# A DLRM tower in one program: table splits over PSUM, dense features loaded transposed, and more selections in front of the pair transposes and of layer 1

## The chip, the cores and the metric

The kernel runs on one core of a Trainium2 chip. The time is that of one execution on the device in microseconds (us). The engines are TensorE (PE: matrix products and transposes), VectorE (DVE), ScalarE (ACT), GpSimd (POOL) and SyncE (SP, which only issues DMAs here). Each runs its own list of instructions in order, and they wait for each other on semaphores.

## The reference, cut to what matters

```python
# ids (2048, 26); 26 tables of 1000 to 125000 rows x 128; dense (2048, 128)
combined = concat([dense[:, None, :], e], axis=1)          # (2048, 27, 128), e[:, f] = tbl_f[ids[:, f]]
inter = einsum('bfd,bgd->bfg', combined, combined)         # 27 x 27 per row
z = concat([dense, inter[:, iu, ju]], axis=1)              # the 351 pairs above the diagonal
h = concat([z, dense], axis=1)                             # (2048, 607)
h = maximum(h @ W_top1 + b_top1, 0)                        # 512
h = maximum(h @ W_top2 + b_top2, 0)                        # 256
y = h @ W_top3                                             # (2048, 1)
```

## The kernel before, in words

The batch of 2048 is worked in 8 blocks n of 256 rows, each of two tiles t of 128. `X` holds, for the block in work, 27 columns (feature 0 is the dense one) of 128 x 256 values, with the 128 dimensions on the partitions.

**Columns of X come in three ways.** Nine small tables (`KEPT`; seven of 8 chunks of 125 rows, two of 10) stay in SBUF: DVE writes one-hot masks of 125 x 256 (`mask`, line 609) into a ring of 24, and PE multiplies each chunk with its mask, once with `table_hi` (L744) and once with `table_lo` (L745); the sum is the column ("a selection", `select(n, j)`, 16 or 20 products). A selection waits for four masks at a time (`STEP`). ACT copies each finished selection to `X` (L451). The other 17 tables are gathered by POOL with indirect DMAs (L379, 17 for each tile, 272 in all) into `rows`, which has three slots; PE transposes them in five groups of a tile (`transposes`, L766), and ACT or DVE copies a group into `X` (L387, L570). The dense column is loaded by SP into the same `rows` and is the first of the four columns of group 0.

**Splits.** Products run on values that are rounded to the short form `fp32r`, so every operand is a rounded part (`hi`, by ACT) and a rest (`lo`, by DVE, L573). A kept table is split once, at the start: ACT rounds `raw` to `table_hi` (L431), DVE subtracts it in one instruction (`split_table(j)`), in front of the table's first masks. `table_hi` and `raw` both lie in SBUF.

**After X.** PE forms the products of all columns of a row (`gram`, L781, one small product for each batch row) in four units u of four quarters q. DVE folds them into `pairs` (26 transposes, L641, "the folds"). PE transposes `pairs` (`pair_transposes`, L792, which waits for the last fold), ACT rounds the result (L474), DVE takes the rest (`pairs_T_rest`, L573), and PE runs layer 1 in four parts m (12 products each, L798), each followed by `h1_out` on ACT (L480) and `h1_rest` on DVE (L665); layer 2 waits for all four `h1_rest`; then layer 3.

**The order is written by hand.** The layers of block n - 1 run inside block n. On PE, block n begins with the selections 2 and 3 (0 and 1 ran in the block before), then the pair transposes, selection 4, part 0 of layer 1, selection 5, part 1, selection 6, transposes of group 0, part 2, and so on. On DVE it begins with the 26 folds, three masks, `pairs_T_rest`, and then masks with the four `h1_rest` between them. In the last block four groups of `last_dense` products (three each) stand behind the last gram, and run while DVE folds. The trace has two records for each gram instruction (4096 for 2048).

**The end of block 0.** ACT rounds the weights (`split_weights`) and copies tile 1's five groups behind that.

## Time and profile before

| what | value |
|---|---|
| time, median of 3 runs | 376.73 us (375.38 to 379.59) |
| the profiled execution's own time | 375.78 us |
| its span on the core | 374.0 us |
| PE busy | 343.7 us, 92% of the span |
| DVE busy | 302.1 us, 81% |
| POOL busy | 263.8 us, 71% |
| ACT busy | 177.6 us, 48% |
| mean granted clock of PE | 0.991 |

"Busy" is the time in which an engine had an instruction in work; on PE the instructions overlap, so that the distance of two starts tells more than one duration. "Idle before" is the pause in front of an instruction, and the releaser is what ended it. "issue" stands for a pause that no semaphore explains. POOL's 272 issues have 80.5 us of such pauses of 0.3 us between them.

### The profile page before, as it was taken

To read this page: it belongs to the slowest core of one execution; us is meant where nothing else is said; L and a number is where in the kernel's file an instruction comes from. 1 tells how busy PE (TensorE), PEld (TensorE's weight loads), DVE (VectorE), ACT (ScalarE), POOL (GpSimd) and SP (SyncE) were. 2 spreads that over 40 slices of the span, in tenths; PEclk is the share of its full clock that TensorE was granted. 3 is DMA by queue.
4 is the path that set the end of the run, shared out by engine and by line. 5 is a ranking of instruction groups with operands and counts; after the bars stand their busy time and mean duration, and the time that the engine had idled before them with its cause. 6 is when DMAs were issued, how large, how long until landed. Compare 5 with 4: busy or idle time off the path is not lost.

```text
span 374.0 us, 14497 instructions
## 1 busy us (share of the span) xinstructions
PE 343.7 (92%) x6276; PEld 312.1 (83%) x6276; DVE 302.1 (81%) x935; ACT 177.6 (48%) x293; POOL 263.8 (71%) x276
## 2 busy tenths in 40 slices
PE   2798869999989999999999999899999999999957
PEld 1797758998789978999789977799789987999746
DVE  1889788997889959998799959899589968994461
ACT  5489882444434542544534542444523543354403
POOL 5888777777777777777777777777777777777200
PEclk9999969999999999999999999999999999999999
DMA  7997653243332433243332433133332332122100
GB/s 160 257 259 195 164 126 80 56 114 85 87 87 58 105 93 90 51 106 94 85 88 59 102 102 83 51 93 93 80 107 57 85 88 80 53 56 53 31 4 0
DMA packets 20391, 34.74 MB, mean 93 GB/s; under 512 B 7651, under 2 KB 10357, under 8 KB 20328
## 3 DMA queue, kind: packets, MB, share of 16 engines
q0 software_dynamic: 8704, 17.84, 21.5%
q1 hardware_dynamic: 11624, 15.98, 14.6%
q8 instruction: 49, 0.80, 0.9%
q14 instruction: 14, 0.11, 0.1%
HBM read 33.79 MB, written 0.01 MB: 90 GB/s over the span
## 4 chain that ended last, share of the span: by engine, by line
PE 76%; SPq 9%; DVE 5%; DMA 3%; ACT 3%; issue 3%; ACTq 0%
PE ps L798 17%; PE ps L744 17%; PE ps L745 15%; PE ps L781 13%; PE ps L766 9%; DVE pairs L641 4%; DMA w1p<-in_b 3%; SPq L332 3%; SPq L313 2%; SPq L338 2%; PE ps L792 2%; PE ps L832 2%; ACT X L387 1%; PE ps L846 1%; DVE pairs L655 1%
## 5 line engine op out<-in xcount | busy, mean ns | idle before, releaser
L379 POOL DMA_INDIRECT rows<-in_tbl,idx x272 | 263.6, 969 | 84.9 <-issue 80.5
L609 DVE TENSOR_SCALAR onehot<-ps 125x256 fp32r<-125x256 f32 x590 | 200.7, 416 | 0.2 <-DVEq L596 0.2
L744 PE MATMUL ps<-onehot,table_hi 125*128 125x256 f32 x608 | 159.4, 298 | 6.0 <-DVE onehot L609 4.2
L745 PE MATMUL ps<-onehot,table_lo 125*128 125x256 f32 x608 | 153.3, 288 | 0.0
L744 PEld LDWEIGHTS ps<-onehot,table_hi 125*128 125x128 f32 x608 | 118.9, 196 | 12.9 <-issue 11.7
L745 PEld LDWEIGHTS ps<-onehot,table_lo 125*128 125x128 f32 x608 | 119.5, 196 | 0.0
L451 ACT COPY X<-ps 128x256 f32<-128x256 f32 x72 | 48.5, 697 | 96.9 <-PE ps L745 64.3
L781 PE MATMUL ps<-X 128*32 128x26 f32 x4096 | 58.6, 195 | 9.0 <-issue 5.9
L781 PEld LDWEIGHTS ps<-X 128*32 128x32 f32 x4096 | 46.3, 111 | 24.3 <-issue 15.2
L570 DVE COPY X<-ps 128x512 f32<-128x512 f32 x28 | 33.5, 1196 | 39.4 <-PE ps L766 39.4
L387 ACT COPY X<-ps 128x384 f32<-128x384 f32 (+1 forms) x52 | 54.6, 1055 | 13.1 <-PE ps L766 12.7
L766 PE MATMUL ps<-ident,rows 128*128 128x128 f32 x288 | 46.1, 283 | 4.9 <-ACT X L387 4.6
L766 PEld LDWEIGHTS ps<-ident,rows 128*128 128x128 f32 x288 | 32.6, 143 | 6.8 <-issue 5.0
L641 DVE STREAM_TRANSPOSE pairs<-ps 128x64 f32<-128x64 f32 x182 | 27.4, 222 | 7.1 <-PE ps L781 6.9
L391 ACT ACTIVATE ps<-ids_i,shift 125x512 f32<-125x512 int32 (+1 forms) x37 | 22.8, 631 | 15.9 <-DVE onehot L609 15.9
L798 PE MATMUL ps<-pairs_T_hi,w1p_hi 123*128 123x256 f32 (+1 forms) x84 | 23.8, 283 | 0.0
L798 PE MATMUL ps<-pairs_T_lo,w1p_hi 123*128 123x256 f32 (+1 forms) x84 | 23.6, 281 | 0.0
L798 PE MATMUL ps<-pairs_T_hi,w1p_lo 123*128 123x256 f32 (+1 forms) x84 | 23.6, 281 | 0.0
L480 ACT ACTIVATE h_hi<-ps 128x256 fp32r<-128x256 f32 x32 | 12.3, 385 | 21.9 <-PE ps L798 18.5
L488 ACT ACTIVATE h<-ps,b_sb 128x256 f32<-128x256 f32 x16 | 7.6, 473 | 27.3 <-PE ps L798 25.0
L798 PE MATMUL ps<-h_hi,w_hi 128*128 128x256 f32 x56 | 19.2, 344 | 0.0
L573 DVE TENSOR_TENSOR table_lo<-raw,table_hi 125x1024 fp32r<-125x1024 f32 (+1 forms) x9 | 11.5, 1282 | 9.4 <-ACT table_hi L431 9.3
(60 smaller groups left out, 296.2 us busy)
## 6 DMA issues: line engine op xcount, KB each, us to landing
ids_i<-in_ids_kept SPq DMA_DIRECT2D x31, 250.0 KB
rows<-in_tbl,idx POOLq DMA_INDIRECT x272
raw<-in_tbl SPq DMA_DIRECT2D x7, 448.0 KB
raw<-in_tbl SPq DMA_DIRECT2D x2, 560.0 KB
rows<-in_dense SPq DMA_DIRECT2D x16, 64.0 KB
w1d<-in_w SPq DMA_DIRECT2D x2, 256.0 KB, 10.5
w_raw<-in_w SPq DMA_DIRECT2D x1, 512.0 KB, 14.1
w1p<-in_w SPq DMA_DIRECT2D x2, 246.0 KB
```

Source lines behind the costliest of these rows:

```text
L379: nc.gpsimd.indirect_dma_start(out=rows[:, t % SLOTS, GATHERED.index(col), :], out_offset=None, in_=tables[col - 1], in_offset=bass.Indire ...
L387: return nc.scalar.copy(dst, src)
L391: return nc.scalar.activation(dst, src, func, bias=shift[0:ROWS_P, at_c:at_c + 1])
L451: nc.scalar.copy(X[:, :, 1 + KEPT[j]], selected(j)).then_inc(s_sel_out, 1)
L570: return nc.vector.tensor_copy(dst, src)
L609: nc.vector.tensor_scalar(onehot[0:ROWS_P, q % RING, :], ps[0:ROWS_P, ID_BANKS[i // 2 % 2], half], float(c), None, ALU.is_equal).then_inc( ...
L641: nc.vector.transpose(pairs[:, :, a:a + 32], src).then_inc(s_fold, 1)
L744: nc.tensor.matmul(selected(j), table_hi[0:ROWS_P, AT[f] + c, :], hot, start=c == 0, stop=False)
L745: nc.tensor.matmul(selected(j), table_lo[0:ROWS_P, AT[f] + c, :], hot, start=False, stop=c == last_c).then_inc(s_used, 1)
L766: last = nc.tensor.transpose(ps[:, TR_BANKS[t % 2][g], j * TILE:(j + 1) * TILE], rows[:, t % SLOTS, GATHERED.index(col), :], ident[:, :])
L781: last = nc.tensor.matmul(ps[32 * s:32 * s + 32, GRAM_BANKS[u], j * COLS:(j + 1) * COLS], X_flat[:, a:a + 32], X[:, b, 0:COLS], start=True ...
L798: last = nc.tensor.matmul(dst, w, x, start=s, stop=e)
```

## The change

Five things change together.

1. **Table splits over PSUM.** Each kept table's split is cut in parts of up to 4 chunks (`PARTS`, 20 in all). PE multiplies a part of `table_hi` by a rounded identity (`copy_part`), which copies it to PSUM bank 7; DVE subtracts that copy (`split_part`). Part k + 1 is copied only when DVE is done with part k. DVE makes three masks behind each part, and POOL's third tile waits for all copies. Tile 0's transposes use bank 4 alone.
2. **The dense features** come transposed from the host and are loaded by block (8 loads of 128 x 256 in place of 16 of 128 x 128). ACT copies them to `X` (`dense_to_X`), and their rounded part and rest are taken from the load itself. Group 0 has three columns, and PE has 16 transposes fewer.
3. **Order of the blocks.** PE runs two and a half selections in front of the pair transposes and one and a half behind them (selection 5 is the one more) in front of layer 1; ACT and DVE follow.
4. **End of block 0.** The copies of tile 1's groups go in front of the splits of the weights on ACT, and two selections' masks in front of them on DVE.
5. **Last block.** The `last_dense` products stand between the grams of that block; DVE's order at the end holds the same instructions, with the dense rest earlier.

```diff
-GROUPS = [[0, 6, 12, 18], [1, 5, 9, 13], [10, 15, 20], [11, 16, 21, 26], [22, 23, 24]]
+SPLIT_CHUNKS = 4
+PARTS = [(i, c, min(c + SPLIT_CHUNKS, CHUNKS[f])) for i, f in enumerate(KEPT) for c in range(0, CHUNKS[f], SPLIT_CHUNKS)]
+
+
+GROUPS = [[6, 12, 18], [1, 5, 9, 13], [10, 15, 20], [11, 16, 21, 26], [22, 23, 24]]
...
+TR_BANKS_FIRST = [4, 4, 4, 4, 4]
+HI_BANK = 7
...
+            def load_dense(n):
+                sp.dma_start(dense_sb[:, n % 2, :], dense_T_v[n]).then_inc(s_dense[n % 2], 16)
...
+            sp.dma_start(ident[:, :], identity).then_inc(s_ident, 16)
...
+                if n + 2 < BLOCKS:
+
+                    sp.wait_ge(s_dT_lo, n + 1)
+                    load_dense(n + 2)
...
+                    pool.wait_ge(s_hi_copy, len(PARTS))
...
+            def dense_to_X(n):
+
+                act.wait_ge(s_dense[n % 2], 16 * (n // 2 + 1))
+                nc.scalar.copy(X[:, :, 0], dense_sb[:, n % 2, :])
...
+                nc.scalar.copy(dense_T_hi[:, :], dense_sb[:, n % 2, :]).then_inc(s_dT_hi, 1)
...
+            act.wait_ge(s_ident, 16)
+            nc.scalar.copy(ident_r[:, :], ident[:, :]).then_inc(s_ident_r, 1)
...
+                        if j == 3:
+                            dense_to_X(0)
...
                     row_numbers(PE_PAIRS + 1)
+                    groups_out(1, 0, 1, 2, 3, 4)
                     split_weights()
-                    groups_out(1, 0, 1, 2, 3, 4)
...
                     select_out(n, 4)
-                    h1_out(n - 1, 0, M1_BANKS[0])
                     if odd:
                         row_numbers(pair + 1)
                     select_out(n, 5)
-                    h1_out(n - 1, 1, M1_BANKS[1])
+                    h1_out(n - 1, 0, M1_BANKS[0])
                     if not odd:
                         row_numbers(pair + 1)
                     select_out(n, 6)
+                    h1_out(n - 1, 1, M1_BANKS[1])
...
+                    dense_to_X(n)
+                    dense_T_out(n)
...
-            def split_table(i):
-                dve.wait_ge(s_hi, i + 1)
-                a, b = AT[KEPT[i]], AT[KEPT[i]] + CHUNKS[KEPT[i]]
-                minus(table_lo[0:ROWS_P, a:b], raw[i][0:ROWS_P], table_hi[0:ROWS_P, a:b]).then_inc(s_lo, 1)
+            def split_part(i, c0, c1):
+
+                dve.wait_ge(s_hi_copy, PARTS.index((i, c0, c1)) + 1)
+                a = AT[KEPT[i]]
+                rounded = ps[0:ROWS_P, HI_BANK, 0:(c1 - c0) * DIM].rearrange("p (c d) -> p c d", d=DIM)
+                nc.vector.tensor_tensor(table_lo[0:ROWS_P, a + c0:a + c1], raw[i][0:ROWS_P, c0:c1], rounded,
+                                        ALU.subtract).then_inc(s_lo, 1)
...
-                        split_table(j)
-                        masks(0, j)
+                        parts = [part for part in PARTS if part[0] == j]
+                        for k, part in enumerate(parts):
+                            split_part(*part)
+                            masks(0, j, 3 * k, 3 * k + 3)
...
-                    masks(n, 5, 0, 3)
+                    masks(n, 5, 0, 5)
                     pairs_T_rest(n - 1)
-                    masks(n, 5, 3)
+                    masks(n, 5, 5)
                     masks(n, 6)
                     h1_rest(n - 1, 0, M1_BANKS[0])
-                    masks(n, 7)
+                    masks(n, 7, 0, 6)
                     h1_rest(n - 1, 1, M1_BANKS[1])
+                    masks(n, 7, 6)
...
+                masks(n, NS + 1)
+                if n:
+                    dense_T_rest(n)
+                    groups_out(2 * n + 1, 1, 3)
+                masks(n, NS + 2)
                 if n == 0:
                     split_weights()
-                masks(n, NS + 1)
-                if n:
-                    groups_out(2 * n + 1, 1, 3)
-                masks(n, NS + 2)
-                if n == BLOCKS - 1:
-                    for i in range(COLS):
-                        last_fold(0, i)
-                dense_T_rest(n)
+                    dense_T_rest(n)
                 masks(n, NS + 3)
                 masks(n, NS + 4)
-            for i in range(COLS):
-                last_fold(1, i)
+            for t in range(2):
+                for i in range(COLS):
+                    last_fold(t, i)
...
+            def copy_part(k):
+
+                i, c0, c1 = PARTS[k]
+                a = AT[KEPT[i]]
+                pe.wait_ge(s_hi, i + 1)
+                if k:
+                    pe.wait_ge(s_lo, k)
+                nc.tensor.matmul(ps[0:ROWS_P, HI_BANK, 0:(c1 - c0) * DIM], ident_r[0:ROWS_P, 0:ROWS_P],
+                                 table_hi[0:ROWS_P, a + c0:a + c1].rearrange("p c d -> p (c d)"),
+                                 start=True, stop=True).then_inc(s_hi_copy, 1)
...
-            for k in range(2):
-                first_row_numbers(k)
+            first_row_numbers(0)
+            pe.wait_ge(s_ident_r, 1)
+            copy_part(0)
+            first_row_numbers(1)
+            copy_part(1)
+            copy_part(2)
+            copied = 3
...
-                        select(0, j)
+                        for half in range(2):
+
+                            while copied < parts_of(j + 1):
+                                copy_part(copied)
+                                copied += 1
+                            select(0, j, half, 2)
+                            if copied < len(PARTS):
+                                copy_part(copied)
+                                copied += 1
...
                     select(n, 2)
                     select(n, 3)
+                    select(n, 4, 0, 2)
                     pair_transposes(n - 1)
-                    select(n, 4)
+                    select(n, 4, 1, 2)
+                    select(n, 5)
                     layer1(n - 1, 0)
-                    select(n, 5)
+                    select(n, 6)
                     layer1(n - 1, 1)
-                    select(n, 6)
...
                 transposes(t + 1, 2)
+                if not more:
+                    last_dense(n, 0)
                 gram(n, 1, 2)
                 transposes(t + 1, 3)
+                if not more:
+                    last_dense(n, 1)
                 gram(n, 1, 3)
                 transposes(t + 1, 4)
                 if n:
@@ -938,14 +985,19 @@
                 gram(n, 2, 1)
                 if more:
                     select(n + 1, 1, 0, 2)
+                else:
+                    last_dense(n, 3)
                 gram(n, 2, 2)
                 if more:
                     select(n + 1, 1, 1, 2)
                 gram(n, 2, 3)
+                if not more:
+
+                    pe.wait_ge(s_y, n)
+                    last_dense(n, 2)
                 for q in range(4):
                     gram(n, 3, q)
             last = BLOCKS - 1
-            last_dense(last, 0, M1)
```

How the lists read now, in three places. `onehot` are masks (on DVE) or their use (on PE), `raw` and `table_lo` belong to the kept tables. **DVE, the start**, before:

```order
L573 TENSOR_TENSOR table_lo<-raw_75,table_hi 125x1024 [waits s_hi]
L609 TENSOR_SCALAR onehot<-ps 125x256 [waits s_idp_pe]
L609 TENSOR_SCALAR onehot<-ps 125x256 x5
L573 TENSOR_TENSOR table_lo<-raw_76,table_hi 125x1024 [waits s_hi]
L609 TENSOR_SCALAR onehot<-ps 125x256 x6
L573 TENSOR_TENSOR table_lo<-raw_77,table_hi 125x1024 [waits s_hi]
```

and now:

```order
L597 TENSOR_TENSOR table_lo<-raw_76,ps 125x512 [waits s_hi_copy]
L629 TENSOR_SCALAR onehot<-ps 125x256 [waits s_idp_pe]
L629 TENSOR_SCALAR onehot<-ps 125x256 x2
L597 TENSOR_TENSOR table_lo<-raw_76,ps 125x512 [waits s_hi_copy]
L629 TENSOR_SCALAR onehot<-ps 125x256 x3
L597 TENSOR_TENSOR table_lo<-raw_77,ps 125x512 [waits s_hi_copy]
L629 TENSOR_SCALAR onehot<-ps 125x256 x3
L597 TENSOR_TENSOR table_lo<-raw_77,ps 125x512 [waits s_hi_copy]
```

One subtraction of 1024 columns has become two of 512, each with its own wait for a copy from PE, and the second stands behind three masks.

**PE, the first selections**, now (before, all eight products of `first_r` stood in a row and the selection followed):

```order
L752 MATMUL ps<-table_hi,ident_r 125x512 [waits s_hi,s_ident_r]
L740 MATMUL ps<-first_r,pick_r 125x256 x4
L752 MATMUL ps<-table_hi,ident_r 125x512 [waits s_lo,s_hi] x2
L777 MATMUL ps<-onehot,table_hi 128x256 [waits s_hot,s_lo]
L778 MATMUL ps<-onehot,table_lo 128x256
```

Three copies stand in front of the first selection; the third one, of the pair in the last row, needs the rounded part of the second table.

**DVE, an inner block, from the folds to the last rest of layer 1**, before:

```order
L641 STREAM_TRANSPOSE pairs<-ps 128x2x32 [waits s_fold] x24
L609 TENSOR_SCALAR onehot<-ps 125x256 [waits s_used] x3
L573 TENSOR_TENSOR pairs_T_lo<-ps,pairs_T_hi 123x256 [waits s_pt_hi] x2
L573 TENSOR_TENSOR pairs_T_lo<-ps,pairs_T_hi 105x256 [waits s_pt_hi]
L609 TENSOR_SCALAR onehot<-ps 125x256 [waits s_used] x5
L609 TENSOR_SCALAR onehot<-ps 125x256 [waits s_used,s_idp]
L609 TENSOR_SCALAR onehot<-ps 125x256 [waits s_used] x7
L665 SCALAR_TENSOR_TENSOR h_lo<-ps,h_hi 128x256 [waits s_h1_hi]
L609 TENSOR_SCALAR onehot<-ps 125x256 [waits s_used] x10
L665 SCALAR_TENSOR_TENSOR h_lo<-ps,h_hi 128x256 [waits s_h1_hi]
L609 TENSOR_SCALAR onehot<-ps 125x256 [waits s_used,s_idp]
L609 TENSOR_SCALAR onehot<-ps 125x256 [waits s_used] x9
```

and now:

```order
L661 STREAM_TRANSPOSE pairs<-ps 128x2x32 [waits s_fold] x24
L629 TENSOR_SCALAR onehot<-ps 125x256 [waits s_used] x5
L590 TENSOR_TENSOR pairs_T_lo<-ps,pairs_T_hi 123x256 [waits s_pt_hi] x2
L590 TENSOR_TENSOR pairs_T_lo<-ps,pairs_T_hi 105x256 [waits s_pt_hi]
L629 TENSOR_SCALAR onehot<-ps 125x256 [waits s_used] x3
L629 TENSOR_SCALAR onehot<-ps 125x256 [waits s_used,s_idp]
L629 TENSOR_SCALAR onehot<-ps 125x256 [waits s_used] x7
L685 SCALAR_TENSOR_TENSOR h_lo<-ps,h_hi 128x256 [waits s_h1_hi]
L629 TENSOR_SCALAR onehot<-ps 125x256 [waits s_used] x6
L685 SCALAR_TENSOR_TENSOR h_lo<-ps,h_hi 128x256 [waits s_h1_hi]
L629 TENSOR_SCALAR onehot<-ps 125x256 [waits s_used] x4
L629 TENSOR_SCALAR onehot<-ps 125x256 [waits s_used,s_idp]
```

`pairs_T_rest` has two masks more in front of it, and the second `h_lo` (rest of layer 1, part 1) stands behind 6 masks of its table and not behind 10. On PE the same stretch goes from pair transposes, 16 products, layer 1 to 8 products, pair transposes, 24 products, layer 1.

## Rows read from the trace of the kernel before

**Rows 1.** The page, part 1: busy us, share of the span and instructions of each engine.

```profile
PE 343.7 (92%) x6276; PEld 312.1 (83%) x6276; DVE 302.1 (81%) x935; ACT 177.6 (48%) x293; POOL 263.8 (71%) x276
```

**Rows 2.** The waits of PE, whole span: us in total, times, longest us.

```profile
PE ps L781 <- issue: 5.9, 6, 2.2
...
PE ps L766 <- ACT X L387: 4.6, 5, 2.6
...
PE ps L792 <- DVE pairs L641: 1.1, 4, 0.3
```

**Rows 3.** Order of time, ACT, the start: start us, us, what [idle before <-releaser].

```profile
11.22 1.04 ACT L431 CAST table_hi<-raw 125x1024 fp32r<-125x1024 f32 x1 [1.92 <-DMA raw<-in_tbl]
...
20.23 0.67 ACT L451 COPY X<-ps 128x256 f32<-128x256 f32 x1 [2.60 <-PE ps L745]
```

**Rows 4.** Order of time, DVE, the start.

```profile
23.12 1.22 DVE L573 TENSOR_TENSOR table_lo<-raw,table_hi 125x1024 fp32r<-125x1024 f32 x1 [1.36 <-ACT table_hi L431]
...
38.09 5.39 DVE L609 TENSOR_SCALAR onehot<-ps 125x256 fp32r<-125x256 f32 x16
...
47.83 1.90 DVE L573 TENSOR_TENSOR w1p_lo<-w1p,w1p_hi 123x512 fp32r<-123x512 f32 x3 [3.75 <-ACT w1p_hi L438]
...
64.65 3.96 DVE L641 STREAM_TRANSPOSE pairs<-ps 128x64 f32<-128x64 f32 x26 [0.94 <-PE ps L781]
```

**Rows 5.** Order of time, PE, first selection and the end of block 0.

```profile
10.63 0.55 PE L744 MATMUL ps<-onehot,table_hi 125*128 125x256 f32 x1 [3.54 <-DVE onehot L609]
...
13.97 0.41 PE L745 MATMUL ps<-onehot,table_lo 125*128 125x256 f32 x1
...
51.53 0.88 PE L766 MATMUL ps<-ident,rows 128*128 128x128 f32 x3 [2.63 <-ACT X L387]
```

**Rows 6.** Order of time, POOL: an issue beside a table split and the last issue.

```profile
15.89 1.57 POOL L379 DMA_INDIRECT rows<-in_tbl,idx  x1 [0.30 <-issue]
...
348.01 0.94 POOL L379 DMA_INDIRECT rows<-in_tbl,idx  x1 [0.30 <-issue]
```

**Rows 7.** Order of time, PE, block 5: selection, transposes of pairs, layer 1, layer 2.

```profile
235.45 0.37 PE L744 MATMUL ps<-onehot,table_hi 125*128 125x256 f32 x1
...
239.55 0.92 PE L792 MATMUL ps<-ident,pairs 128*123 128x128 f32 x6
...
242.22 0.28 PE L798 MATMUL ps<-dense_T_hi,w1s_hi 128*128 128x256 f32 x1
...
258.43 0.37 PE L798 MATMUL ps<-h_hi,w_hi 128*128 128x256 f32 x1
```

**Rows 8.** Order of time, DVE, block 5.

```profile
239.42 1.05 DVE L609 TENSOR_SCALAR onehot<-ps 125x256 fp32r<-125x256 f32 x3
...
240.48 1.09 DVE L573 TENSOR_TENSOR pairs_T_lo<-ps,pairs_T_hi 123x256 fp32r<-123x256 f32 x3
...
241.48 4.39 DVE L609 TENSOR_SCALAR onehot<-ps 125x256 fp32r<-125x256 f32 x13
...
253.85 1.22 DVE L570 COPY X<-ps 128x512 f32<-128x512 f32 x1 [0.69 <-PE ps L766]
...
257.89 0.41 DVE L665 SCALAR_TENSOR_TENSOR h_lo<-ps,h_hi 128x256 fp32r<-128x256 f32 x1
```

**Rows 9.** Order of time, ACT, block 5: first part of layer 1.

```profile
243.84 0.39 ACT L480 ACTIVATE h_hi<-ps 128x256 fp32r<-128x256 f32 x1 [0.73 <-PE ps L798]
```

**Rows 10.** Order of time, PE, the end of the program.

```profile
352.29 0.55 PE L766 MATMUL ps<-ident,rows 128*128 128x128 f32 x3
...
358.90 0.39 PE L798 MATMUL ps<-dense_T_hi,w1s_hi 128*128 128x256 f32 x1
...
362.55 0.92 PE L792 MATMUL ps<-ident,pairs 128*123 128x128 f32 x6 [1.96 <-DVE pairs L655]
```

**Rows 11.** Stretches of one us: us, busy by engine, PEclk, DMA share, GB/s.

```profile
50.00:51.00 1.00, 0.00 (x0) 0.00 (x0) 0.99 (x2) 1.00 (x2) 1.00 (x1) 0.72 0.67 152
...
57.00:58.00 1.00, 1.00 (x37) 0.89 (x37) 1.00 (x4) 0.07 (x1) 0.69 (x2) 0.86 0.05 16
```

77 lines of the change are left out of this document (31 added, 46 removed).

## The prediction

> **What bounds the kernel now.** I read the totals first: PE is busy for 92% of the span [rows 1], so the reader should expect other engines to matter only where PE waits. The list of its waits says how little that is [rows 2]: 5.9 us of pauses that no semaphore explains, all in the grams, 4.6 us for ACT's copies, of which 2.6 in one place, and 1.1 us for the folds in front of the pair transposes. Then I followed the engines in order of time through three stretches: the start, where DVE and ACT set the pace [rows 3, 4]; block 5 as a pattern for the inner blocks, where PE runs nearly without a pause and DVE's chain of rests ends just ahead of layer 2 [rows 7 to 9]; and the end [rows 10]. POOL issues gathers without ever being held up, and its last one leaves at 348.01 [rows 6], 4.3 us ahead of the transposes that need it, at 352.29 [rows 10].
>
> The sum is made against the profiled execution's own 375.78 us (span 374.0), which lies 0.95 us under the median of 376.73; one per cent, about what a measurement can tell, is 3.8 us.
>
> **Part 1, the start: -0.2 us.** Before, PE's first selection begins at 10.63 [rows 5]. Now three copies stand ahead, and the third needs the second table's rounded part: ACT began that at 11.22 and took 1.04 [rows 3]. One more load is issued ahead of the tables, which I put at 0.4; so the copy runs at 12.7 and the selection starts at about 13.2, 2.6 us later. PE is in its slow stretch there: 16 products from 10.63 to 13.97 are 0.22 us each [rows 5]. Some of the delay goes, since before PE also waited for masks; I put ACT's first copy to X at 22, where it was 20.23 and had waited 2.60 for PE [rows 3]. Behind it in ACT's list is the rounding for which DVE waited 1.36 us until 23.12 [rows 4]; a mask round and a rounding later DVE starts this table at 25.8, 2.7 us late. From there DVE was busy without a pause. Two subtractions of 512 columns for one of 1024 cost one more start each, some 0.06 us, 0.4 in all, so the masks of the first selection of block 1 end at 46.5 and not at 43.4 (38.09 + 5.39 [rows 4]).
>
> This is paid back before the folds. Between 43.4 and the folds at 64.65 DVE lost 3.75 and 0.94 us in waits [rows 4], which leaves 16.6 us of work. With masks in front of the weights' splits and tile 1's copies earlier, I count waits of 0.4 (row numbers) and 1.0 (ACT's rounding): 46.5 + 16.6 + 1.4 = 64.5. Where the first stall goes, DVE is late next: PE's 2.63 us wait for ACT at 51.53 [rows 5] vanishes, but PE then waits for the folds. Bounds: -1.5 if PE gets its fast clock earlier, +2.5 if the copies hold DVE in each table. The 20 copies themselves cost PE some 0.25 us each when fast, beside DVE's work of over 3 us a table; if DVE were not the slower one there, they would cost 5 us. The third tile's gathers wait for the last copy at about 42; 34 issues at 1.25 bring POOL there at 45, so that wait is free.
>
> **Part 2, blocks 1 to 7: +5.6 us.** Take block 5 [rows 7, 8, 9], with its first selection at 235.45 as zero. Before: pair transposes at 4.10, layer 1 at 6.77, layer 2 at 22.98. DVE begins masks at 3.97, the pairs' rests at 5.03 and the last rest of layer 1 at 22.44; that rest ends 0.13 before layer 2 starts, so layer 2 is already tied to it.
>
> Now PE runs 40 products first, where 32 and the change of operands took 4.10, so 0.12 each: pair transposes at 4.10 + 8 x 0.12 = 5.06. The rests came 0.93 after the transposes (240.48 - 239.55), so at 5.99. DVE's five masks of 0.34 end at 5.66: idle 0.33. The rests take 1.00 (to 241.48), three masks follow, the last done at 8.1. PE wants these for the second half of selection 5 at 7.75 (5.06, 0.67 for the transposes, 16 products and a change): it stands for 0.5 us, and layer 1 starts at 9.25. ACT rounds its first part 1.62 later (243.84 - 242.22) in 0.39; DVE could take the rest at 11.30 and is free at 10.67: idle 0.63. Part 1 of layer 1 comes after 12 and 16 products (1.42 + 1.92) at 12.59, its rest at 14.64; DVE, after one rest and six masks, is free at 13.64: idle 1.0. Idle in sum 1.96, where before it was 0.69 [rows 8] and some 0.05. The instructions up to the last rest are the same, so that rest, and layer 2 with it, starts **1.2 us later**. Nothing behind it takes this back: from layer 2 on PE goes through as before.
>
> In two blocks the folds were late before (the list has 0.3 as the longest, [rows 2]), and the half selection covers that: 0.9 there. Block 7 makes no masks for a next block and pays only PE's 0.5. That is 4 x 1.2 + 2 x 0.9 + 0.5 = 7.1. Back come one transpose less in each block's second tile, 7 x 0.1, and narrower copies by ACT (three columns for four) where PE had waited for them: outside the 2.6 the list holds 2.0 us in four waits [rows 2], of which I give back 3 x 0.25. Net 5.6. Bounds: -2.0 in sum if no mask is ever late, +8.5 if nothing comes back and block 7 pays fully. The added ACT work (a copy to X of about 0.7 and a rounding of about 0.4 a block) lies in ACT's idle half; if that cover were gone, group 2's copy would hold PE by up to 1 us a block.
>
> **Part 3, the last block: +0.5 us.** The four `last_dense` groups ran from 358.90 [rows 10] beside the folds and cost nothing. Now they lie in the gram stretch: four times three products and a change of operands, 0.45 each, 1.8 us as the upper bound. Against this, PE had its longest pause of 2.2 us in that stretch [rows 2], which the interleaving can fill; lower bound -0.3. I take 0.5, nearer to the pause, because it recurs wherever grams run long.
>
> **Part 4, PE's clock at the end: +1.5 us.** With `last_dense` gone from there, PE is idle from the last gram to the pair transposes: 362.55 - 358.90 = 3.65 us, where it was 1.96 [rows 10]. In the start a pause of 2.63 us [rows 5] brought the granted clock from full (2.4 GHz) to half (1.2 GHz): it reads 0.72 from 50 to 51 and 0.86 from 57 to 58 [rows 11], so the slow level held for some 5.8 us of work after 51.53. At 0.22 against 0.12 us a product 5.8 us lose 2.6; a pause of 1.96 lost nothing. Between 0 and 2.6 I take 1.5, nearer to the price, since the pause is longer than the one that cost it. The Trainium skill, TensorE: Matmul & The Clock Gate, section "What's actually happening", says that the clock is gated to 1.2 GHz when PE has been idle and passes fully once it has been busy; with that rule alone the sum would take the full 2.6, and by the end stretch of this trace, 0.
>
> **Sum:** 375.8 - 0.2 + 5.6 + 0.5 + 1.5 = **383.2 us**, slower by 1.7% of the median.
>
> **Rivals.**
>
> *The masks come in time (22%).* If DVE is faster to the three masks than I count, or PE later, the blocks only gain: -2.0. Sum 375.8 - 0.2 - 2.0 + 0.5 + 1.5 = 375.6. For it: PE alone bounds these blocks now. Against it: the arithmetic of [rows 7, 8], where the idle pieces come from the order of the lists.
>
> *The gathers are the hidden pace, and the kernel gets faster (12%).* An issue beside a table split takes 1.57 us, one without 0.94 [rows 6]; eight of the 272 between 12.89 and 37.74 are so stretched, 5.2 us together. The changed split reads one operand from PSUM, and the pairs' rests, which also do, never stretch an issue. If the 4.3 us between the last issue and its transposes are all latency, PE follows POOL's pace, and the whole gain arrives: 375.8 - 5.2 = 370.6, the blocks' stalls hiding in that wait. It decides where an issue plus its landing takes over 4 us. Against it: the list of waits has none of PE for a gather. The Trainium skill, SBUF — State Buffer, section "SBUF: two separate sides", has DVE instructions with two SBUF inputs take a port pair that GpSimd shares, as an exclusive lock; the stretched issues agree with it.
>
> *The start is slower too (14%).* PE idles some 2.5 us before the first pair transposes, like the 2.63 above, and the slow level falls on block 1: +2, and the start's own +2.5 from its bound, less the 1.5 that then may not come at the end: 383.2 + 3.0 = 386.2.
>
> **How the numbers follow.** The forecast has 50%, two per cent are for the rest. Its own range is 379.5 to 386.5, from the parts' bounds; a twelfth of it lies within 1% of 376.7. The 80% range is 374 to 387: it takes in the masks in time and most of the slow start, and leaves out the gathers' case. Slower by over 1% (above 380.5): 0.46 + 0.14 = 0.60. Within 1%: 0.04 + 0.20 + 0.02 = 0.26. Faster: 0.12 + 0.02 = 0.14.
>
> **What would show it.** Part 1: first selection near 13.2, DVE's folds of block 0 starting near 64.5, no pause of PE for ACT near 51. Part 2: in a block, a wait of PE for masks (about 0.5) in selection 5, waits of DVE for ACT's rounding (about 0.6 and 1.0) ahead of the first two rests of layer 1, layer 2 at about 24.2 from the first selection. Part 3: the pause in the last grams shorter. Part 4: a granted clock of 0.5 behind a pause of over 3 us near the end. POOL's issues in the start should all read 0.94, and the last leave near 343. I would be wrong if DVE's idle pieces are absent, if layer 2 stays at 23.0, or if PE turns out to wait for rows.

## The result, and the profile after

The changed kernel takes 386.94 us (median of 4 runs, 385.32 to 388.03), the kernel before 376.73 (375.38 to 379.59). Ratios leave out the few executions that took over 1.5% more than the fastest of their kernel. The ratio is 1.0261, 95% interval [1.0217, 1.0306]: slower, by some 10 us. The profiled execution took 386.45 us, with a span of 384.6 us against 374.0. The work is the same: PE has 6280 instructions for 6276, and DVE's busy time is 301.0 us for 302.1. PE's busy time rose all the same, from 343.7 to 349.6 us, part of it at the lower clock, and its idle time from 30.3 to 35.0 us [rows 1]. So in these two executions the loss is waiting and clock. Over more executions it is waiting: the mean granted clock is 0.973 to 0.987 in the changed kernel's four, 0.981 on average, and 0.979, 0.981 and 0.983 on average in the executions of the kernel before that the experiments were compared with. The 0.991 of the profiled one before is above every one of those 66 (0.964 to 0.986), which matters for the end of the program. From the page of the changed kernel, busy time, clock and chain:

```profile
PE 349.6 (91%) x6280; PEld 314.1 (82%) x6280; DVE 301.0 (78%) x946; ACT 176.5 (46%) x302; POOL 257.9 (67%) x276
...
PEclk9999999899999999999999999999999999999959
...
PE 52%; DVE 26%; issue 3%; ACT 2%; DVEq 0%
```

PE has 76% of the chain before and 52% now, DVE 5% and now 26%. Cutting the span at the first layer-3 matmul of each block gives three stretches: the start (to layer 3 of block 0, 97.37 before, 101.90 now), six periods (255.40, 258.28) and the end (layer 3 of block 6 to that of block 7, 18.18, 21.44): +4.5, +2.9, +3.3.

**The start.** DVE's waits ahead of its subtractions, in the changed kernel for a copy (L752) on PE and before for ACT's rounding (us in total, times, longest):

```profile
DVE table_lo L597 <- PE ps L752: 13.9, 10, 8.1
...
DVE table_lo L573 <- ACT table_hi L431: 9.3, 3, 6.8
```

The longest of each is the first, for a table to be there at all. Behind it DVE waits 5.8 us in nine places now, and waited 2.5 us in two before.

In order of time on PE, around tile 0's second group of transposes, the following copy, and the last two pieces (start us, us, what, [idle before]):

```profile
32.82 0.63 PE L796 MATMUL ps<-ident,rows 128*128 128x128 f32 x4 [1.77 <-ACT X L397]
...
34.24 0.40 PE L752 MATMUL ps<-table_hi,ident_r 125*125 125x512 f32 x1
...
45.02 0.35 PE L752 MATMUL ps<-table_hi,ident_r 125*125 125x256 f32 x1 [0.70 <-DVE table_lo L597]
46.25 0.39 PE L777 MATMUL ps<-onehot,table_hi 125*128 125x256 f32 x1 [0.88 <-DVE table_lo L597]
```

The transposes wait for ACT to empty their single bank, the copy stands behind them, and DVE stands idle until it comes. The two longest of DVE's nine waits, 1.65 and 1.37 us, are of this kind. The same kernel on DVE:

```profile
34.67 0.69 DVE L597 TENSOR_TENSOR table_lo<-raw,ps 125x512 fp32r<-125x512 f32 x1 [1.65 <-PE ps L752]
...
42.59 0.69 DVE L597 TENSOR_TENSOR table_lo<-raw,ps 125x512 fp32r<-125x512 f32 x1 [1.37 <-PE ps L752]
...
46.12 3.39 DVE L629 TENSOR_SCALAR onehot<-ps 125x256 fp32r<-125x256 f32 x10
...
58.30 1.90 DVE L590 TENSOR_TENSOR w1p_lo<-w1p,w1p_hi 123x512 fp32r<-123x512 f32 x3 [2.17 <-ACT w1p_hi L448]
...
68.48 1.66 DVE L661 STREAM_TRANSPOSE pairs<-ps 128x64 f32<-128x64 f32 x11
```

The last row is the folds of block 0, at 64.65 before [rows 4]. The next rows are PE's pair transposes, and two stretches (us, busy by engine, PEclk, DMA share, GB/s): PE idles 2.52 us, and the granted clock is 0.50, the 1.2 GHz level, in the 3 us from 73. Before, the low clock lay around 52:54 instead, between the two rows of [rows 11].

```profile
72.47 0.82 PE L822 MATMUL ps<-ident,pairs 128*123 128x128 f32 x4 [2.52 <-DVE pairs L661]
```

```profile
50.00:54.00 4.00, 3.85 (x207) 3.01 (x197) 3.87 (x12) 2.57 (x4) 3.08 (x4) 1.00 0.75 109
73.00:76.00 3.00, 3.00 (x16) 3.00 (x15) 3.00 (x11) 1.61 (x5) 2.23 (x3) 0.50 0.17 44
```

**Block 5**, on DVE and PE of the changed kernel, to hold against [rows 7, 8]:

```profile
246.45 1.09 DVE L590 TENSOR_TENSOR pairs_T_lo<-ps,pairs_T_hi 123x256 fp32r<-123x256 f32 x3
247.46 3.73 DVE L629 TENSOR_SCALAR onehot<-ps 125x256 fp32r<-125x256 f32 x11
251.68 0.42 DVE L685 SCALAR_TENSOR_TENSOR h_lo<-ps,h_hi 128x256 fp32r<-128x256 f32 x1 [0.50 <-ACT h_hi L492]
252.02 2.07 DVE L629 TENSOR_SCALAR onehot<-ps 125x256 fp32r<-125x256 f32 x6
255.00 0.42 DVE L685 SCALAR_TENSOR_TENSOR h_lo<-ps,h_hi 128x256 fp32r<-128x256 f32 x1 [0.91 <-ACT h_hi L492]
```

```profile
248.59 0.38 PE L777 MATMUL ps<-onehot,table_hi 125*128 125x256 f32 x1 [0.23 <-DVE onehot L629]
...
264.46 0.39 PE L828 MATMUL ps<-h_hi,w_hi 128*128 128x256 f32 x1 [0.41 <-DVE h_lo L685]
```

DVE waits twice for ACT's rounding while the masks that could fill those pauses stand behind; it is late by that later, and PE waits for `h_lo` ahead of layer 2. Layer 2 comes 23.72 us after selection 2 (240.74), 22.98 before [rows 7].

**The end.** PE of the changed kernel, and four stretches:

```profile
366.28 1.02 PE L811 MATMUL ps<-X 128*32 128x26 f32 x66 [1.74 <-issue]
370.87 1.64 PE L822 MATMUL ps<-ident,pairs 128*123 128x128 f32 x6 [3.57 <-DVE pairs L675]
```

```profile
366.00:367.00 1.00, 0.72 (x61) 0.72 (x64) 0.00 (x0) 0.00 (x0) 0.00 (x0) 0.73 0.00 0
367.00:376.00 9.00, 5.43 (x45) 5.30 (x38) 4.72 (x29) 1.12 (x3) 0.00 (x0) 0.50 0.01 2
376.00:377.00 1.00, 1.00 (x8) 1.00 (x8) 0.19 (x1) 0.38 (x1) 0.00 (x0) 0.65 0.00 0
377.00:378.00 1.00, 1.00 (x11) 1.00 (x10) 0.51 (x2) 0.38 (x1) 0.00 (x0) 1.00 0.00 0
```

That is some 10 us at the low level. It begins in the microsecond from 366, right behind the 1.74 us pause in the grams and ahead of the pause of 3.57 us, and lasts through that one. Pair transposes to layer 2 take 7.67 us here and 5.31 in the profiled execution before [rows 10].

### The profile page after: what moved, and what is told of

Read it like the earlier page. It is cut to its first block, busy times and chain, and to the rows that moved or that the text cites. A ratio compares the mean times of both kernels' runs of the same rounds, so it can differ in the third digit from the quotient of the medians.

```text
span 384.6 us, 14525 instructions
## 1 busy us (share of the span) xinstructions
PE 349.6 (91%) x6280; PEld 314.1 (82%) x6280; DVE 301.0 (78%) x946; ACT 176.5 (46%) x302; POOL 257.9 (67%) x276
## 4 chain that ended last, share of the span: by engine, by line
PE 52%; DVE 26%; issue 3%; ACT 2%; DVEq 0%
DVE onehot L629 15%; PE ps L828 13%; PE ps L811 11%; PE ps L777 10%; PE ps L778 8%; DVE pairs L661 5%; PE ps L796 4%; PE ps L862 2%; DVE X L587 2%; PE ps L875 2%; DVE pairs_T_lo L590 1%; DVE h_lo L685 1%; PE ps L822 1%; ACT X L397 1%; DVE pairs L675 1%
## 5 line engine op out<-in xcount | busy, mean ns | idle before, releaser
L389 POOL DMA_INDIRECT rows<-in_tbl,idx x272 | 257.7, 947 | 85.7 <-issue 81.1
L778 PE MATMUL ps<-onehot,table_lo 125*128 125x256 f32 x608 | 151.6, 286 | 0.9 <-issue 0.9
L397 ACT COPY X<-ps 128x384 f32<-128x384 f32 (+1 forms) x52 | 49.7, 961 | 15.9 <-PE ps L796 15.4
L796 PE MATMUL ps<-ident,rows 128*128 128x128 f32 x272 | 43.4, 279 | 4.4 <-ACT X L397 3.8
L796 PEld LDWEIGHTS ps<-ident,rows 128*128 128x128 f32 x272 | 30.2, 140 | 6.8 <-issue 5.7
L685 DVE SCALAR_TENSOR_TENSOR h_lo<-ps,h_hi 128x256 fp32r<-128x256 f32 x32 | 13.5, 424 | 14.8 <-ACT h_hi L492 14.8
L597 DVE TENSOR_TENSOR table_lo<-raw,ps 125x512 fp32r<-125x512 f32 (+1 forms) x20 | 13.1, 657 | 14.0 <-PE ps L752 13.9
```

What stands on the lines that cost most here:

```text
L389: nc.gpsimd.indirect_dma_start(out=rows[:, t % SLOTS, GATHERED.index(col), :], out_offset=None, in_=tables[col - 1], in_offset=bass.Indire ...
L397: return nc.scalar.copy(dst, src)
L778: nc.tensor.matmul(selected(j), table_lo[0:ROWS_P, AT[f] + c, :], hot, start=False, stop=c == last_c).then_inc(s_used, 1)
L796: last = nc.tensor.transpose(ps[:, tr_bank(t, g), j * TILE:(j + 1) * TILE], rows[:, t % SLOTS, GATHERED.index(col), :], ident[:, :])
```

## The experiments

Twelve kernels ran. All are told by their ratio to the kernel before on the same chip, since that stood at medians of 376.73, 376.81, 378.29 and 378.02 us in the four comparisons. Each kernel's three stretches are from its one profiled execution, and the clock is not the same in each: in the start it was at 0.50 for most of 34 to 40 us in E5, E11 and E12 and of 31 to 37 in E7, and for none of that time in the others; E5 and E10 have such a stretch inside a period too.

| kernel | ratio [95%] | start | six periods | end |
|---|---|---|---|---|
| before | 1 | 97.37 | 255.40 | 18.18 |
| changed | 1.0261 [1.0217, 1.0306] | 101.90 | 258.28 | 21.44 |
| E1 splits undone | 1.0083 [1.0054, 1.0111] | 98.73 | 257.33 | 19.84 |
| E2 block order undone | 1.0093 [1.0062, 1.0124] | 102.94 | 253.90 | 19.50 |
| E3 last block undone | 1.0174 [1.0136, 1.0212] | 101.56 | 257.55 | 19.83 |
| E4 all three undone | 1.0034 [1.0006, 1.0062] | 99.86 | 252.96 | 19.83 |
| E5 changed, end filled | 1.0176 [1.0137, 1.0215] | 104.37 | 259.77 | 17.78 |
| E6 changed, masks moved | 1.0145 [1.0099, 1.0190] | 101.03 | 256.73 | 20.17 |
| E7 before, one bank | 0.9999 [0.9972, 1.0027] | 98.28 | 255.01 | 19.74 |
| E8 dense load alone | 1.0013 [0.9980, 1.0046] | 97.42 | 253.72 | 21.32 |
| E9 dense load, end filled | 1.0005 [0.9977, 1.0032] | 97.53 | 253.91 | 18.82 |
| E10 before, end filled | 0.9981 [0.9950, 1.0012] | 96.16 | 257.90 | 17.91 |
| E11 end of block 0 undone | 1.0128 [1.0077, 1.0179] | 101.21 | 258.90 | 19.52 |
| E12 dense load and splits | 0.9980 [0.9947, 1.0013] | 102.13 | 253.88 | 19.31 |

**E1, the splits undone.** PE's copies and `split_part` go; the old split, two banks, late identity come back.

```diff
-            split_part(*part)
-            masks(0, j, 3 * k, 3 * k + 3)
+        split_table(j)
+        masks(0, j)
```

> The changed kernel with its table parts split from SBUF again: no copies of rounded parts to PSUM, tile 0's transposes in their two banks, the identity loaded behind the dense transfer. The blocks' order and the last block stay changed. Theory A (costs of the three places add up: start about +4.5 us up to layer 3 of block 0, blocks 1 to 7 about +2.9, end about +3.3): layer 3 of block 0 starts near 97.5 instead of 101.9 and the kernel takes about 382.5 us, 1.015 of the kernel before. Theory B (the start's loss is the moved order of selection, not the copies): within 1 us of the changed kernel, about 386.5. Theory C (the gathers set the pace again once their issues are slowed by splits that read SBUF): 385 to 387, with gather-bound waits in the blocks.

It gained 1.8 points, more than theory A's 1.1. By trace the start is 3.2 us shorter, where A had 4.4, the periods 1.0 and the end 1.6 besides. Theory C is out for the blocks, but PE waits for a gather in the start:

```profile
51.41 0.90 PE L796 MATMUL ps<-ident,rows 128*128 128x128 f32 x3 [4.14 <-DMA rows<-in_tbl,idx]
```

The second tile's last gather is issued here by 50.62, in the changed kernel by 44.97, and there PE does not wait for rows.

**E2, the blocks' order undone.** PE's list, ACT's and DVE's of blocks 1 to 7 as before.

```diff
-    select(n, 4, 0, 2)
     pair_transposes(n - 1)
-    select(n, 4, 1, 2)
-    select(n, 5)
+    select(n, 4)
     layer1(n - 1, 0)
-    select(n, 6)
+    select(n, 5)
```

> The changed kernel with one part alone undone: in blocks 1 to 7 the selections, copies and masks stand around the pairs' transposes and layer 1 as in the kernel before. Theory A (the masks of selection 5 keep VectorE from the rests, 0.41 us a block from layer 3 to layer 3): 384.0 us, block periods back at a mean of 42.6 us, TensorE waiting less than 0.2 us a block on h_lo ahead of layer 2. Theory B (the period is set elsewhere, by the gathers or by a cycle of TensorE and ScalarE, and the moved order only shifts the waits): 386 to 387 us.

Theory A, and larger: the six periods fall by 4.4 us, to 1.5 less than before. So the order alone costs 0.73 us a block, and something else in the change had given part of it back. In its block 5 DVE no longer waits for ACT, and layer 2 waits for nothing:

```profile
245.08 4.39 DVE L629 TENSOR_SCALAR onehot<-ps 125x256 fp32r<-125x256 f32 x13
249.38 0.41 DVE L685 SCALAR_TENSOR_TENSOR h_lo<-ps,h_hi 128x256 fp32r<-128x256 f32 x1
249.72 3.40 DVE L629 TENSOR_SCALAR onehot<-ps 125x256 fp32r<-125x256 f32 x10
253.03 0.41 DVE L685 SCALAR_TENSOR_TENSOR h_lo<-ps,h_hi 128x256 fp32r<-128x256 f32 x1
```

**E3, the last block undone.** The four `last_dense` go back behind the grams.

```diff
-    last_dense(n, 0)
...
+    for m in range(M1):
+        last_dense(last, m)
     pair_transposes(last)
```

> The changed kernel with the last block's dense products of layer 1 back behind its grams. Theory A (the end lost 3.3 us: 0.9 because the grams end later, 2.35 because TensorE idles in the last folds, falls to its lower clock and does the pairs' transposes and layers 1 to 3 of the last block in part at it): 383.6 us, clock of TensorE never at 0.50 in the last 15 us, first layer-3 product of the last block 18.2 us after that of block 6. Theory B (the clock falls anyway, since TensorE still idles some 2 us): 386 us.

0.9 points were gained, as theory A's time had it, but not by its way: the clock still fell, and the end took 19.83 us, not 18.2. Theory A's "never at 0.50" failed. The end gives 1.6 us of the gain in the trace.

**E4, all three undone** (E1, E2 and E3 together).

> The changed kernel with all three of these undone: what is left of the change is the transposed load of the dense tile and the order at the end of block 0. Theory A (the three account for all of the loss): 376 us, 0.995 to 1.003 of the kernel before. Theory B (they overlap in part, or a loss lies in what is left): 378 to 380 us.

1.0034: between the theories, near A. The single gains (1.8, 1.7, 0.9 points) sum to 4.4 and together they give 2.3: the three losses are not independent. In the part that is left, DVE waits for the weights' rounding, which ACT now does behind tile 1's groups, and those behind a gather:

```profile
55.63 1.90 DVE L587 TENSOR_TENSOR w1p_lo<-w1p,w1p_hi 123x512 fp32r<-123x512 f32 x3 [7.43 <-ACT w1p_hi L447]
```

**E5, the end filled.** The last block's dense products stay in the grams, and are made twice more behind them.

```diff
+    for stop in (True, False):
+        for m in range(M1):
+            last_dense(last, m, stop)
     pair_transposes(last)
```

> The changed kernel, the last block's dense products still inside the grams, and behind the grams the same twelve products twice again (24 matmuls of 128x128x256, about 3 us at full clock), so that TensorE works through most of the last folds. Nothing else changes, the result neither. Theory A (the end of the changed kernel loses some 2.4 us since TensorE idles for 3.6 us and falls to the lower clock): the granted clock stays at 1.00 from the last grams to the end, the first layer-2 product comes 5.3 us behind the first pair transpose (7.67 in the changed kernel), and the time is 2 to 2.5 us less, 384.5. Theory B (the clock falls for another reason than the pause, as it also fell where the pause was 1.3 us): pairs to layer 2 stays at 6.7 or more and the time at 386 to 387.

Theory A, though the work on PE grew. The pair transposes (373.51) to layer 2 (378.83) take 5.32 us, and the clock holds in all of it:

```profile
373.51 0.92 PE L822 MATMUL ps<-ident,pairs 128*123 128x128 f32 x6 [0.57 <-DVE pairs L675]
...
378.83 0.28 PE L891 MATMUL ps<-h_hi,w_hi 128*128 128x256 f32 x1
```

```profile
369.00:375.00 6.00, 5.25 (x100) 4.80 (x100) 4.02 (x28) 0.92 (x3) 0.00 (x0) 1.00 0.01 3
```

The ratio fell by 0.85 points, some 3 us. (This profiled execution was the slowest of its four, 386.74 us. Its start was 2.5 us longer than the changed kernel's, with the same instructions up to there: the clock was low in it where the changed kernel's was not, and the wait at 45.02 there comes at 47.53 here.) The same stretch in the changed kernel, in E5 and in E12:

```profile
34.00:40.00 6.00, 5.62 (x39) 4.60 (x37) 4.83 (x12) 5.94 (x11) 4.72 (x5) 1.00 0.59 183
34.00:40.00 6.00, 6.00 (x26) 5.15 (x25) 2.81 (x7) 5.25 (x10) 4.63 (x5) 0.50 0.68 190
34.00:40.00 6.00, 6.00 (x28) 5.15 (x27) 2.54 (x6) 5.44 (x10) 4.67 (x5) 0.54 0.67 185
```

**E6, masks moved.** DVE's list only.

```diff
+    masks(n, 7, 0, 2)
     h1_rest(n - 1, 0, M1_BANKS[0])
-    masks(n, 7, 0, 6)
+    masks(n, 7, 2)
     h1_rest(n - 1, 1, M1_BANKS[1])
-    masks(n, 7, 6)
```

> The changed kernel with one list altered: in blocks 1 to 7 VectorE makes two masks of selection 7 ahead of the first rest of layer 1 and the other twelve ahead of the second rest, where the changed kernel has none and six, and eight behind. It puts masks into the times in which VectorE waits for ScalarE's rounding (0.50 and 0.91 us a block). Theory A (the loss in the blocks is that masks stand at the wrong places of VectorE's list): TensorE's 0.40 us wait for h_lo ahead of layer 2 goes, the block's period falls by 0.4 us, 384.5 us. Theory B (what costs is the order on TensorE and ScalarE, three selections ahead of layer 1, whichever order the masks have): 386 to 387.5 us, as undoing the order in full gave 380.65.

Theory A in kind, and 1.2 points where it had 0.6: the wait for `h_lo` ahead of layer 2 is gone, and PE's busy time between the first and last of the six periods' marks is 247.69 us instead of 249.23. The periods fall by 1.6 us, not 2.4; 2.8 us of the order's 4.4 stay. So the masks' place is part of the cost. The rest lies in PE's and ACT's lists or in the five masks ahead of the pairs' rests, which stayed; which of these was not tried.

**E7, one bank in the kernel before.**

```diff
+TR_FIRST = [4, 4, 4, 4, 4]
...
+    def tr_bank(t, g):
+        return TR_BANKS[t % 2][g] if t else TR_FIRST[g]
```

> The kernel before with one alteration: the five groups of transposes of tile 0 all go to one PSUM bank instead of two, as in the changed kernel, which needs the other bank for its copies. Each group then waits for ScalarE's copy of the group before. Theory A (this alone is a good part of the start's loss): TensorE waits at the third to fifth group, layer 3 of block 0 starts 1 to 2.5 us later than at 97.37, 378 to 379 us. Theory B (the one bank costs only because VectorE waits for the copies that stand behind the transposes in TensorE's row, which this kernel has not): less than 0.5 us, 376.7 to 377.2.

Theory B: PE waits 2.54 us for ACT at the second group, and no time is lost that the runs can show. The start of its trace is 0.9 us later. Its end tells something else:

```profile
358.96 0.57 PE L785 MATMUL ps<-X 128*32 128x26 f32 x43 [2.15 <-issue]
...
363.11 0.92 PE L796 MATMUL ps<-ident,pairs 128*123 128x128 f32 x6 [1.96 <-DVE pairs L659]
```

```profile
365.00:368.00 3.00, 3.00 (x16) 3.00 (x15) 0.12 (x1) 0.35 (x1) 0.00 (x0) 0.50 0.00 0
```

The same code as before, the same two pauses to the hundredth, 2.15 and 1.96 us [rows 10], and here the clock falls and the end takes 19.74 us.

**E8, the dense load alone.** E4 with the end of block 0 as before too (ACT's lines here, DVE's as in E11).

```diff
-    groups_out(1, 0, 1, 2, 3, 4)
     split_weights()
+    groups_out(1, 0, 1, 2, 3, 4)
```

> The kernel before with one part of the change alone: the dense tile comes transposed in one transfer a block, and dense_T and its rest are made from it in the middle of the block. The splits, the order of selections, the end of block 0 and the last block stand as before. Theory A (the dense load gains some 0.4 us a block, as the periods of the last experiment showed, 42.16 against 42.57, and the end of block 0 as changed loses 1 to 2.5): layer 3 of block 0 near 97.4, 374 us, 0.990 to 0.997 of the kernel before. Theory B (the gain in the periods is chance, or is given back at the end by the lower clock): 376 to 378 us.

The periods are 1.7 us shorter than before (PE busy 247.28 us in them instead of 248.68; the two dense transposes a block are gone), but the runs show 1.0013: theory B. The end took 21.32 us: grams with pauses of 2.83 and 2.25 us that no semaphore explains, and the clock at 0.50 from 358 to 363. From the pair transposes on the clock is full, 5.33 us to layer 2, so what this trace loses it loses in the grams.

**E9, the same with the end filled.**

```diff
-    for m in range(M1):
-        last_dense(last, m)
+    for stop in (True, False):
+        for m in range(M1):
+            last_dense(last, m, stop)
```

> The kernel before with the transposed dense load alone, and behind its last grams the last block's twelve dense products made twice instead of once, so that TensorE works through nearly all of the last folds. Its periods were 42.29 us in the trace of the same kernel without the second set (42.57 in the kernel before), and its end took 21.32 us from layer 3 to layer 3, most of it at the lower clock. Theory A (the clock is what the end loses; the blocks gain 1.7 us in all): first pair transpose to layer 2 5.3 us, end near 17.8 us, 0.990 to 0.996 of the kernel before. Theory B (the second set delays the pair transposes as much as the clock costs, or the gain of the periods is chance): 0.998 to 1.003.

Theory B, 1.0005. In the trace the filled stretch ran at full clock (pair transposes to layer 2 5.21 us), but the clock had fallen ahead of it, at the 2.15 us pause in the grams, and by the ratio nothing was won that the runs can show.

**E10, the kernel before, end filled.**

```diff
-    last_dense(last, 0, M1)
+    last_dense(last, 0, M1, True)
+    last_dense(last, 0, M1, False)
```

> The kernel before with one alteration: the last block's twelve dense products are made twice. In the profiled execution of the kernel before, the clock did not fall at the end (pair transposes to layer 2 in 5.31 us), though TensorE had paused 2.15 and 1.96 us; in four other kernels with pauses like these it did (6.6 to 6.9 us). Theory A (that execution was lucky, most executions of the kernel before lose about 1.5 us at the end): 0.995 to 0.998 of the kernel before. Theory B (the kernel before does not lose the clock): 0.999 to 1.003.

0.9981, an interval that holds both theories: not settled by the time. By trace it behaves as A says (5.31 us, end 17.91).

**E11, the end of block 0 undone.** ACT's list as in E8, and DVE's:

```diff
+    if n == 0:
+        split_weights()
     masks(n, NS + 1)
...
     masks(n, NS + 2)
     if n == 0:
-        split_weights()
         dense_T_rest(n)
```

> The changed kernel with the end of block 0 alone as before: ScalarE rounds the weights of layer 1 ahead of its copies of tile 1, and VectorE makes their rests ahead of the masks of the next selections. The trace of the changed kernel has VectorE waiting 2.17 us for w1p_hi at 56, and the folds of block 0 start at 68.48. Theory A (the moved rounding holds VectorE by that much): the wait for w1p_hi goes, folds start 1.5 to 2.2 us earlier, 385 us (0.6 % less than the changed kernel). Theory B (VectorE is late by its own work, so that it only waits elsewhere): 386.5 to 387.

1.3 points less, twice theory A's. DVE's wait of 2.17 us for `w1p_hi` goes (1.16 us of it comes back as a pause for no releaser), yet the folds start at 68.25, only 0.23 earlier. The low clock hides the rest: it lay at 0.55 in 34:40 here, and PE's wait for `table_lo` that the changed kernel has at 45.02 comes at 46.37. From that wait to the folds are 21.88 us instead of 23.46, the 1.6 us of theory A. PE then has less to wait for the pairs (0.49 us instead of 2.52), and the clock stays up (1.00 in 73:77, where the changed kernel has 0.50 in 73:76):

```profile
72.24 0.92 PE L823 MATMUL ps<-ident,pairs 128*123 128x128 f32 x6 [0.49 <-DVE pairs L661]
```

```profile
73.00:77.00 4.00, 3.20 (x27) 3.00 (x26) 4.00 (x13) 1.87 (x5) 3.08 (x4) 1.00 0.35 71
```

The start of its trace is 0.7 us shorter, 2.0 from that wait on, and the end 1.9, so part of the 1.3 points, some 5 us, is not explained by it.

**E12, dense load and splits**, against E8 the splits alone.

```diff
-    split_table(j)
-    masks(0, j)
+    for k, part in enumerate(parts):
+        split_part(*part)
+        masks(0, j, 3 * k, 3 * k + 3)
```

> The kernel before with the transposed dense load and the splits from PSUM copies (with tile 0's transposes in one bank and the identity loaded early), all else as before; against the kernel with the dense load alone (1.0013 of the kernel before, layer 3 of block 0 at 97.42) only the splits differ. Theory A (the copies, waiting for each other through VectorE and standing behind the transposes of tile 0, cost the start 3 us): layer 3 of block 0 at 100 to 101, folds of block 0 at 67 instead of 64.13, 1.008 to 1.012. Theory B (as forecast, the start gains or loses nothing by them; the loss arises only with the moved weights): 1.000 to 1.003.

Theory B by the runs: 0.998, where E8 has 1.0013. Theory A by the trace: start at 102.13, folds at 69.75. That execution took 380.14 us and the median of the kernel's ten was 377.36, so its start was a long one: like E5's it ran at the low clock in 34:40, which E8's did not. E8's profiled execution, 377.29 us, lies below its kernel's median of 379.40, so the two traces are from opposite sides. Even so all seven traces with the splits in PSUM have starts of 101.03 or more, and none of the other seven over 99.86. Part of it comes back, since PE stands for 0.8 us near 50 and not for 2 to 4, as in all kernels without the splits but E7: the clock is 1.00 in 50:54 in all seven with the splits, and 0.61 or less in all seven without. The executions agree: the mean granted clock is 0.987 in the nine of E12 that the ratio counts, 0.978 in the ten of E8. That the splits lose time by waits and win it back by the clock fits all of this; how much each is worth, the runs do not show.

## Why the prediction was right or wrong

The forecast was 383.2 us, slower by over 1%: the sign and the range held, but the time came out at 386.9, at the range's upper edge, and as the sum of parts of which one was far off. The result is that of the rival **"the start is slower too"** (386.2), which I gave 14%. Its account of the start is what happened, with PE's pause of 2.52 us ahead of the first pair transposes and the low clock on block 1. Its total is right by luck: it kept +5.6 for the blocks, which came to less, and took the loss of clock at the end away, which came.

**The start, -0.2: wrong, +4.5 us in the trace.** I added up copies and splits on each engine, and saw that PE would not wait for ACT near 51 (right), and the first selection near 13.2 (13.30). Two steps failed. The first is that the fifth table's start, 25.8 in the sum, was carried on to the end of the masks behind the splits, 46.5, as if DVE went on without a pause as it did before. It started that table at 24.57, then stood 3.8 us for copies, and the masks ended at 49.51 (46.12 + 3.39). With five groups in one bank, a group waits for ACT (1.77, 0.77 us), the copies stand in the same list behind it, and DVE waits for those. The second is the waits behind that, which I counted as 1.4 us and which are 0.62 and 2.17, the latter for weights whose rounding had been moved; the work between was 16.2 us, near my 16.6. That is how the folds, at 64.5 in the sum, came at 68.48, and the pause ahead of the pair transposes put the low clock on block 1, as the rival said. One bank alone costs nothing that the runs show (E7), nor do the splits without the moved weights and order (E12); with them the splits are worth 1.8 points (E1). What couples them I can name only in part. The splits and the moved weights both make DVE late for block 0's folds (without the splits they start at 65.72 in E1, with them at 68.48; of the kernels without splits, E8 has them at 64.13 and E4, with the weights moved, at 65.80), PE idles for it, and the low clock follows the idling. The size of the coupling stays open, and part of it may be the clock of the executions, by which E12 gains on E8.

**Blocks 1 to 7, +5.6: right in mechanism, too large.** The waits are where I put them: DVE for ACT's rounding, then PE. Their sizes: DVE idles 0.50 and 0.91 us where I had 0.63 and 1.0, and the 0.33 ahead of the pairs' rests is not there, so 1.41 in all for 1.96; PE waits 0.23 us in selection 5, not 0.5; layer 2 comes at 23.72, 0.74 later than before and not 1.2. Six periods gave +2.9, or +4.4 against the same kernel in the old order (E2); they leave out the first block's share, which lies in the start. The 1.5 between is the dense load's gain (E8: -1.7), for which the sum had 0.7 and 0.75. The rival "the masks come in time" is refuted by the rows.

**The last grams, +0.5: not shown.** From layer 3 of block 6 to the last folds the changed kernel took 7.16 us for 6.24, but the five other kernels with the products in the grams took 5.83 to 6.55, and E3, with them behind, 6.37. The pause in the grams did get shorter, 1.74 us for 2.15.

**The clock at the end, +1.5: the mechanism right in part, the base wrong.** The pause of 3.57 us came, near the 3.65 forecast, and the low clock cost 2.35 us from pair transposes to last layer 3; with the pause filled layer 2 was back at 5.32 us (E5). In the changed kernel's trace, though, the clock had fallen ahead of that pause. E2's shows it alone: 1.00 in the grams, then the same pause, then the fall, and 6.59 us to layer 2 for 5.31, 1.3 us near the 1.5 of the sum:

```profile
366.66 0.72 PE L821 MATMUL ps<-ident,pairs 128*123 128x128 f32 x3 [3.58 <-DVE pairs L675]
...
362.00:366.00 4.00, 0.76 (x66) 0.65 (x65) 2.87 (x23) 0.00 (x0) 0.00 (x0) 1.00 0.01 4
367.00:370.00 3.00, 3.00 (x17) 3.00 (x16) 1.27 (x3) 1.12 (x3) 0.00 (x0) 0.50 0.00 0
```

But I took the profiled end before, 18.18 us at full clock, as what the kernel does. That execution was a lucky one: all ten other traces without filling show the low level in the end, which takes 19.31 us or more in each, E7 with the very same pauses. So a good part of the +3.3 is a comparison against a lucky execution; undone by E3 the end gave 1.6 us in the trace, and filled by E5 the program some 3 us. The Trainium skill, TensorE: Matmul & The Clock Gate, section "What's actually happening", calls the number of matmuls run cold "run-variable", different between runs of one kernel; E7 beside the kernel before agrees, with the same instructions at the end and 19.74 against 18.18 us.

**The gathers' rival: refuted.** The issues read 0.94 us while the tables are split (slowest of 33 in 10:50 0.948, before 1.974), the last gather left at 342.88 as forecast, 17 us ahead of its transposes, and the kernel was slower. In this point the measurement agrees with the Trainium skill, SBUF — State Buffer, section "SBUF: two separate sides", on the port that DVE's two-input instructions and GpSimd share: with one input in PSUM the stretched issues are gone, and the two that are left, 1.19 us at 58.63 and 1.50 at 60.12, stand beside the weights' splits, which still read both inputs from SBUF. What the freed POOL bought is in the start alone: PE waits for rows there in E1 (4.14 us) and E4 (3.62), which split from SBUF, and not in the changed kernel. Behind the start nobody waited for POOL long.

No variant tried beats the kernel before by more than the measurement tells; the best are E12, 0.9980 [0.9947, 1.0013], and E10, 0.9981 [0.9950, 1.0012].

## What to carry to other kernels

When a step is handed to an in-order engine, ask what it stands behind there; the copies were 0.40 us each, and the longest waits for them came from transposes ahead of them that waited for a bank. Masks that come ahead of a result someone waits for belong into the pauses of their engine, so read those pauses first and size the pieces by them. And where a stretch rests on the clock being kept through a pause of about 2 us, take its duration from several executions: one trace may show the lucky one. Before two traces are compared, look at the granted clock of the stretch in both.

## What the runs showed of the hardware

- The same instructions with the same pauses (2.15 and 1.96 us) kept a granted clock of 1.00 in one kernel and fell to 0.50 in another (E7). The low stretch at the end was between some 3.4 us (E2, E3, E7) and some 10 us (the changed kernel).
- A pause of 3.57 us filled with 24 matmuls that repeat work already done made the program some 3 us faster (E5).
- The pauses of PE that no semaphore explains go with the loading of instructions: the fourteen traces have 27 of 1 us or more, and each ends 1.2 to 1.6 us after a 16 KB packet of the instruction queue has landed. The one in the last grams before is 356.24 to 358.39, its packet 356.09 to 357.08. So a change elsewhere in a list can move such a pause into another stretch, as in E8's end.
- Executions of one kernel differ by some 5 us (E8: 376.65 to 381.31, E12: 375.14 to 380.60, those that the ratios count), and the granted clock goes with it: of E12's, those at a mean of 0.991 or more took 375.14 to 376.83 us, those at 0.982 or less 377.83 or more. One place of it is the start: 101.90 and 104.37 us with the same instructions up to there (changed kernel and E5), at 1.00 and 0.50 in 34:40.
